# Eight convolution output slots instead of four, and the mix added in place in its load slots

## The edit

`gst` gets four more slots, laid over the buffer `yst`, so that a step writes slots 0 to 3 and the next one slots 4 to 7. The mix's sum is written over the loaded `y` in `xr`, and is stored from there; each of its four slots has its own semaphore `out_done`. A slot is loaded again only when its store has landed, and that load is issued one step later than before. Phase D waits for the stores of the mix as well before it loads its first data.

```diff
+GST = 8
+        gst += [yst2[:, i * OUT3:(i + 1) * OUT3] for i in range(4)]
...
-        g_out = [sem(f"g_out{s}") for s in range(4)]
+        g_out = [sem(f"g_out{s}") for s in range(GST)]
+        out_done = [sem(f"out_done{s}") for s in range(XSLOTS)]
...
-            def load_y(n, j, s):
-                sp.wait_ge(x_used, n * XQ + j * 4 + (NCH + 1 + s))
+            def load_y(n, j, s, free):
+                if free:
+                    sp.wait_ge(out_done[s], (n - 1) * OI + j * 16)
+                else:
+                    sp.wait_ge(x_used, n * XQ + j * 4 + (NCH + 1 + s))
...
-                             .rearrange("n h p x -> p (n h) x"), yst[s % 2]).then_inc(y_out[s % 2], 16)
+                             .rearrange("n h p x -> p (n h) x"), xr[s]).then_inc(out_done[s], 16)
...
-            def mix_group(n, j, s, more):
+            def mix_group(n, j, s, first, more):
                 store_out(n, j, s)
+                if s or not first:
+                    if s == 0 or more:
+                        load_y(n, j + (1 if s else 0), (s + 3) % 4, True)
                 if more:
-                    load_y(n, j + 1, s)
                     if s % 2:
...
             def conv_group(n, j, g, slots):
                 for s in slots:
                     sp.wait_ge(conv_out, n * P + j * 16 + (4 * g + s + 1 + CR))
-                    sp.dma_start(g_dram[...], gst[s]).then_inc(g_out[s], 16)
+                    sp.dma_start(g_dram[...], gst[4 * (g % 2) + s]).then_inc(g_out[4 * (g % 2) + s], 16)
...
             def phase_d(n):
-                for s in range(4):
-                    sp.wait_ge(g_out[s], n * (16 * P // 4) + 16 * (P // 4 + 1))
+                for s in range(GST):
+                    sp.wait_ge(g_out[s], n * GI + 16 * (P // GST + 1))
+                if not isinstance(n, int):
+                    for s in range(XSLOTS):
+                        sp.wait_ge(out_done[s], (n - 1) * OI + OI)
...
@@ ScalarE, conv_block
-                        act.wait_ge(g_out[s], n * (16 * P // 4) + jj * 128 + (i * 64 + 16 * (g + 1)))
-                        S.copy(gst[s]..., conv_groups(ps[s][:, 0:OUT3]))
+                        slot = 4 * (g % 2) + s
+                        act.wait_ge(g_out[slot], n * GI + jj * 64 + (i * 32 + 16 * (g // 2 + 1)))
+                        S.copy(gst[slot]..., conv_groups(ps[s][:, 0:OUT3]))
...
@@ VectorE, mix_add
-                dve.wait_ge(y_out[g % 2], (n - 1) * YI + j * 32 + (YI // 2 + 16 * (g // 2 + 1)))
                 for h in range(KH):
-                    ins = V.tensor_tensor(yst[g % 2][:, h, :], ps[4 + h][:, :], xr[g][:, h, :], ALU.add)
+                    ins = V.tensor_tensor(xr[g][:, h, :], ps[4 + h][:, :], xr[g][:, h, :], ALU.add)
```

More of the change, by code:

```diff
@@ L244, in build @@
         XI1 = 16 * NCH // XSLOTS
-        YI = 16 * NCH
+        YI = 16 * NCH // 2
+        GI, OI = 16 * P // GST, 16 * NCH // XSLOTS
         J4 = NCH // 4
@@ L292, in phase_a @@
                     for i in range(2):
-                        sp.wait_ge(y_out[i], (n - 1) * YI + (YI // 2 + 16))
+                        sp.wait_ge(y_out[i], (n - 1) * YI + (YI + 16))
                         sp.sem_inc(passed["sp"], 1)
@@ L333, in store_out @@
                 sp.dma_start(out_d[bass.ds(n - 1, 1), :, :, bass.ds((j * 4 + s) * CHUNK, CHUNK)]
-                             .rearrange("n h p x -> p (n h) x"), yst[s % 2]).then_inc(y_out[s % 2], 16)
+                             .rearrange("n h p x -> p (n h) x"), xr[s]).then_inc(out_done[s], 16)
             def start_mix(n, gated):
                 for i in range(2):
-                    sp.wait_ge(y_out[i], (n - 1) * YI + (YI // 2 + 16))
+                    sp.wait_ge(y_out[i], (n - 1) * YI + (YI + 16))
                     sp.sem_inc(passed["sp"], 1)
                 for s in range(2):
-                    load_y(n, 0, s)
+                    load_y(n, 0, s, False)
                 sp.wait_ge(l_dve, (n - 1) * LD + LD)
@@ L368, in conv_group @@
                     sp.wait_ge(conv_out, n * P + j * 16 + (4 * g + s + 1 + CR))
-                    sp.dma_start(g_dram[bass.ds(j * 16 + (4 * g + s), 1)].rearrange("c x y h f -> (c x y) (h f)"), gst[s])\
-                        .then_inc(g_out[s], 16)
+                    sp.dma_start(g_dram[bass.ds(j * 16 + (4 * g + s), 1)].rearrange("c x y h f -> (c x y) (h f)"),
+                                 gst[4 * (g % 2) + s])\
+                        .then_inc(g_out[4 * (g % 2) + s], 16)
             def phase_c(n, mix):
@@ L374, in phase_c, with groups @@
                     start_mix(n, True)
-                def groups(j, g, before):
+                def groups(j, g, before, first=False):
                     conv_group(n, j, g, (0, 1))
                     if mix and before:
-                        mix_group(n, j if g else j - 1, (g + 3) % 4, before > 1)
+                        mix_group(n, j if g else j - 1, (g + 3) % 4, first, before > 1)
                     conv_group(n, j, g, (2, 3))
                 for g in range(4):
-                    groups(0, g, 2 if g else 0)
+                    groups(0, g, 2 if g else 0, g < 2)
                 with sp.Fori(1, J4 - 1) as j:
@@ L389, in phase_c @@
                     if g == 1:
-                        for s in range(4):
-                            sp.wait_ge(g_out[s], n * (16 * P // 4) + 16 * (EARLY // 4 + 1))
+                        for s in range(GST):
+                            sp.wait_ge(g_out[s], n * GI + 16 * (EARLY // GST + 1))
                             sp.sem_inc(passed["sp"], 1)
@@ L395, in phase_c @@
                 if mix:
-                    mix_group(n, J4 - 1, 3, False)
+                    mix_group(n, J4 - 1, 3, False, False)
             def phase_d(n):
-                for s in range(4):
-                    sp.wait_ge(g_out[s], n * (16 * P // 4) + 16 * (P // 4 + 1))
+                for s in range(GST):
+                    sp.wait_ge(g_out[s], n * GI + 16 * (P // GST + 1))
+                    sp.sem_inc(passed["sp"], 1)
+                if not isinstance(n, int):
+                    for s in range(XSLOTS):
+                        sp.wait_ge(out_done[s], (n - 1) * OI + OI)
+                        sp.sem_inc(passed["sp"], 1)
                 sp.wait_ge(x_used, n * XQ + (CX + 2 * NCH))
@@ L456, in _ @@
             start_mix(B, False)
-            with sp.Fori(0, J4 - 1) as j:
+            for g in range(4):
+                mix_group(B, 0, g, True, True)
+            with sp.Fori(1, J4 - 1) as j:
                 for g in range(4):
-                    mix_group(B, j, g, True)
+                    mix_group(B, j, g, False, True)
             for g in range(4):
-                mix_group(B, J4 - 1, g, False)
-            for s in range(2):
-                sp.wait_ge(y_out[s], 16 + B * YI)
+                mix_group(B, J4 - 1, g, False, False)
+            for s in range(XSLOTS):
+                sp.wait_ge(out_done[s], B * OI)
         @block.gpsimd
@@ L600, in conv_block @@
                         act.wait_ge(conv_ready, n * P + jj * (2 * CB) + (i * CB + 4 * g + s + 1 + CY))
-                        act.wait_ge(g_out[s], n * (16 * P // 4) + jj * 128 + (i * 64 + 16 * (g + 1)))
-                        S.copy(gst[s].rearrange("p (g e s) -> p g e s", e=2, g=GROUPS), conv_groups(ps[s][:, 0:OUT3]))\
+                        slot = 4 * (g % 2) + s
+                        act.wait_ge(g_out[slot], n * GI + jj * 64 + (i * 32 + 16 * (g // 2 + 1)))
+                        S.copy(gst[slot].rearrange("p (g e s) -> p g e s", e=2, g=GROUPS), conv_groups(ps[s][:, 0:OUT3]))\
                             .then_inc(conv_out, 1)
@@ L936, in project_out @@
                                   ps[4 + s % 2][:, 0:ROWS * M].rearrange("p (y m) -> p y m", y=ROWS)).then_inc(xp_out, 1)
+                for s in range(4, GST):
+                    dve.wait_ge(g_out[s], n * GI + 16 * (P // GST + 1))
+                    dve.sem_inc(passed["dve"], 1)
                 block_sum(0, 0)
```

## The computation

```python
# layer 0, for each image
h    = einsum(x, pw1_w) + pw1_b                  # 1x1 convolution, 256 -> 256
mask = top 128 of 256 channels by a small gate on mean(h)
h    = relu(h);  offsets = tanh(mean(h) @ off_w.T + off_b)
sel  = (h * mask)[:, :128]
outs = depthwise 3x3, 5x5, 7x7 of sel, with taps scaled and shifted by offsets
y    = einsum(concat(outs), pw_w[:, :384]) + pw_b + x
# layer 1, for each image
p    = einsum(y, w_in)                           # 256 -> 16 maps
f    = fft2(p); hist = histogram over angle of |f|; two peaks -> gain
e    = ifft2(f * gain).real
out  = y + einsum(e, w_out)                      # 16 -> 256, "the mix"
```

## The kernel as it stood

| quantity | value |
|---|---|
| median time of 3 runs | 4759.99 us (4758.89 to 4765.35) |
| time of the profiled execution | 4754.21 us |
| its span | 4752.4 us |
| TensorE matmul busy | 4119.8 us (87%) |
| VectorE busy | 2855.4 us (60%) |
| ScalarE busy | 2555.5 us (54%) |
| GpSimd busy | 1471.2 us (31%) |
| HBM read, written | 666.27 MB, 478.15 MB |
| mean granted clock | 0.94 |

### Its profile

The page is one execution under the profiler, slowest core; times in us unless marked ns, Lnnn a source line. Parts: engine busy times, 40 slices in busy tenths (PEclk is TensorE's granted clock), DMA queues, the critical chain, the costliest instruction groups (busy, mean ns, idle before and its releaser), DMA issues.

```text
span 4752.4 us, 104321 instructions
## 1 busy us (share of the span) xinstructions
PE 4119.8 (87%) x31008; PEld 2881.2 (61%) x31008; DVE 2855.4 (60%) x5691; ACT 2555.5 (54%) x4265; POOL 1471.2 (31%) x1416
## 2 busy tenths in 40 slices
PE   7789978899788997889978999789997899978973
PEld 4676656666576655666566565665656656566650
DVE  5872479625795257842679427793368823787233
ACT  5674556545565455654656546564465644565420
POOL 1345113350143502334024440334303252122520
PEclk9899989999899998999989999899998999989985
DMA  5369649995499955998569984799747997489948
GB/s 164 115 215 333 224 115 309 321 327 184 135 314 330 321 166 159 309 332 293 168 182 315 333 294 141 210 313 329 267 143 229 315 332 249 132 256 313 335 166 296
DMA packets 869375, 1186.36 MB, mean 250 GB/s; under 512 B 122622, under 2 KB 519343, under 8 KB 869072
## 3 DMA queue, kind: packets, MB, share of 16 engines
q1 hardware_dynamic: 819920, 1144.61, 72.6%
q0 software_dynamic: 49152, 37.87, 3.8%
HBM read 666.27 MB, written 478.15 MB: 241 GB/s over the span
## 4 chain that ended last, share of the span: by engine, by line
PE 52%; DVE 15%; issue 10%; DMA 10%; SPq 7%; ACT 4%; DVEq 0%; ACTq 0%
PE ps L1316 21%; PE ps L1326 9%; DMA conv_out<-work 8%; PE ps L1175 5%; DVE work L872 4%; PE ps L1263 4%; SPq L369 3%; PE ps L1159 3%; DVE work L877 2%; DVE work L723 2%; ACT side L575 2%; PE ps L1164 2%; PE ps L1182 2%; ACT work L602 1%; PE ps L1171 1%
## 5 line engine op out<-in xcount | busy, mean ns | idle before, releaser
L1263 PE MATMUL ps<-work,arena 128*128 128x384 f16 x3072 | 1056.1, 344 | 188.9 <-DVE work L877 127.8
L929 DVE SCALAR_TENSOR_TENSOR yst<-ps,xr 128x512 f32<-128x512 f32 x512 | 329.7, 686 | 1053.6 <-PE ps L1316 1050.5
L478 POOL DMA_DIRECT2D ends<-arena x384 | 209.7, 548 | 2117.4 <-DVE arena L732 1214.9
L1263 PE MATMUL ps<-work,side 128*128 128x224 f16 x3072 | 812.8, 265 | 14.5 <-ACT side L575 13.5
L1316 PE MATMUL ps<-work,pwh 128*128 128x512 f16 x3072 | 755.2, 383 | 70.8 <-issue 70.7
L602 ACT COPY work<-ps 128x384 f32<-128x384 f32 x1024 | 469.0, 483 | 577.2 <-DMA conv_out<-work 425.9
L1263 PE MATMUL ps<-work,ends 128*128 128x192 f16 x3072 | 769.9, 251 | 0.0
L872 DVE TENSOR_TENSOR work<-work,k_mask 128x2304 f16<-128x2304 f16 x512 | 691.2, 1350 | 4.4 <-PE ps L1263 0.7
L1263 PEld LDWEIGHTS ps<-work,arena 128*128 (+1 forms) x3072 | 443.9, 144 | 330.1 <-issue 298.0
L513 POOL TENSOR_TENSOR work<-work 128x1536 f16<-128x1536 f32 x128 | 397.0, 3102 | 633.4 <-ACT work L627 633.4
L1316 PEld LDWEIGHTS ps<-work,pwh 128*128 128x128 f16 x3072 | 303.6, 104 | 384.0 <-issue 84.4
(11 more groups left out here) (197 smaller groups left out, 6422.2 us busy)
## 6 DMA issues: line engine op xcount, KB each, us to landing
xr<-in_x SPq DMA_DIRECT2D x512, 512.0 KB, 7.3
conv_out<-work SPq DMA_DIRECT2D x1024, 192.0 KB, 4.1
block_out<-yst SPq DMA_DIRECT2D x256, 512.0 KB, 5.8
xr<-block_out SPq DMA_DIRECT2D x256, 512.0 KB, 5.7
out<-yst SPq DMA_DIRECT2D x256, 512.0 KB, 4.4
arena<-conv_out SPq DMA_DIRECT2D x128, 768.0 KB, 8.1
work<-conv_out SPq DMA_DIRECT2D x120, 768.0 KB, 7.9
work<-in_onehot SPq DMA_DIRECT2D x40, 585.0 KB, 4.5
```

The lines of the kernel that those rows point to most:

```text
L929: ins = V.scalar_tensor_tensor(out=yst[g][:, h, :], in0=ps[2 * g + h][:, :], scalar=1.0 / (PW1_SCALE * PW_SCALE), in1=xr[s][:, h, :], op0= ...
L1263: return T.matmul(out, lhs, rhs, start=start, stop=stop, skip_group_check=True)
```

## A guess before measuring

The prediction took the DMA engines, busy 0.99 of the time at 312 GB/s in phase C, to limit the gain from removed waits. From 4760 us, -42 for waits and +10 for phase D's start gave 4728 us, range 4670 to 4775.

## Timing with the edit

The kernel now needs 1.3% less time.

The changed kernel took 4701.3 us (median of 4 runs, 4688.81 to 4705.87) beside 4759.44 us for the kernel before (4757.54 to 4765.35). The ratio is 0.9872, with a 95% interval of 0.985 to 0.9893: 58 us faster. The profiled execution took 4705.87 us, with a span of 4704.1 us.

A forecast was written before the change was run, and what follows sets the result against it.

The forecast's parts named there:

- the waits go round by VectorE: Phase C: blocked ScalarE delays VectorE's low-taps copy (13.4 us), the banded table comes late, and TensorE waits 16.6 us.
- The direct way: Phase C: TensorE waiting itself for ScalarE's copy into a slot; the prediction said it rarely does.
- only a third of the waits would be gained: Phase C: of at most 17.7 us per image, 6 us gained, 42 us in all, the DMA engines being busy.
- the mix's own store wait: Phase C: VectorE's 4.3 us per image waiting for a slot of the mix's store, to be removed by the change.
- The step to phase D: Phase D's first load waits for the mix's last store: about 1.5 us per image, 10 us in all.
- The last mix: The mix alone at the end: keeps its transfers in flight and should not move.
- The sum: Whole kernel: 4760 - 42 + 10 = 4728 us.
- The slower way: SyncE stands at the new store-landing wait, delaying convolution stores 0.2 us per step: about 4805 us; slower by over 0.2%: 0.22.

## Afterwards

### Why the prediction was right on the way and near on the total, and where its sum was off

**The main cause.** Four more slots for the convolution's results make the kernel faster. With four, ScalarE stood 426 us over the kernel waiting for a store to land, and came late with the copy that VectorE's low taps need; VectorE waited 103 us for that, almost all within phase C, and TensorE waited for VectorE. With eight slots added alone, the mix untouched, these waits are 18 us and 10 us, phase C falls from 199.9 to 187.3 us in each of seven images, and the kernel takes 4669.8 us beside 4752.5. That is the whole gain and more.

**That the waits go round by VectorE: right.** The prediction traced ScalarE's wait through the low-taps copy to the banded table. In the changed kernel VectorE's wait for that copy fell by 90 us over the kernel (103.3 to 13.1 us), and phase C got 7 x 13.0 = 91 us shorter. VectorE's own work stayed at 179.8 us per phase C, in 199.9 us before and 186.9 us after. The direct way does not explain the gain: TensorE's own wait for ScalarE's copies did not fall, from 59.6 us over the kernel to 28.8 + 45.5 = 74.3 us. These are readings of the traces; no run moves the low-taps copy by itself.

**That only a third of the waits would be gained: wrong.** The prediction took 17.7 us per image as the most to be had, and a third of it as the gain, 6 us, since the DMA engines were busy 0.99 of the time at 312 GB/s. Phase C gained 13.0 us per image, three quarters, and about all of the 13.4 us that VectorE had waited for the low-taps copy. The share of 0.99 was no ceiling: the changed kernel moved the same bytes at 332 GB/s and a share of 1.02. With 256 KB less to load for each chunk of the mix, phase C got only 1.1 us shorter, at VectorE's 39.76 busy us in 40. What ended the gain was VectorE's own work. The Trainium skill, Perfetto Trace Analysis, section Identifying the Most-Contended Engine, states that occupancy is misleading for the 16 DMA engines. The traces agree: the share was 0.97 to 0.98 over a phase C that more slots then shortened by 13 us, and 1.00 to 1.01 over one that fewer bytes shortened by only 1.1 us.

**That the mix's own store wait was part of the gain: wrong.** The prediction counted 4.3 us per image for it within the 17.7. With the slots alone that wait stayed, at 49.0 us over the kernel (43.5 before), and phase C was only 0.4 us longer than in the changed kernel. With the sum in place alone and four slots, phase C did not shorten (200.8 us), and the kernel was slower, 4771.4 us beside 4752.5.

**The step to phase D: the wait was sized about right, and a larger one was left out.** The prediction gave 1.5 us per image to phase D's new wait for the last store of the mix. SyncE stood there for 6.7 us over seven images, 1 us each. But the step got longer by 4.3 us per image, 30 us in all: the wait for the convolution's own last stores, which the prediction left as it was, rose from 12.8 to 32.0 us over the kernel. It takes both parts of the change: with four slots and the sum in place the step was 3.7 us, with eight slots and the mix untouched 3.5 us, beside 2.6 before and 7.0 with both. With phase D's wait for the mix moved to each slot's own load, the step was 4.8 us, 15 us less over the kernel, and the total 11 to 18 us less, which is near the spread of the runs. Why the last convolution stores land later stays open.

**The last mix: wrong.** It was to keep its pace, and took 7.9 us longer in the profiled execution. The two other runs with the whole `y` and the sum in place show this too, 115.7 us with four slots and 115.6 us with phase D's waits moved, beside 110.0 before; the slots alone do not (110.1). A load of `y` now waits for a store's landing, and SyncE stood at that for 34.7 us in the last mix. The loads of the enhanced maps stand behind it in SyncE's order, and TensorE's wait for them in the last mix rose from 45.2 to 54.3 us. The link fits the trace, but no run moved those loads alone.

**The sum.** The prediction's -42 + 10 gave 4728 us. The terms measured in the profiled executions are -91 for phase C, +30 for the step, +8 for the last mix, and +6 between phase D and the next phase C that no run explains, -48 together with the rest of the span. The medians say -58, as the profiled execution of the changed kernel was the slowest of its four. The gain was put too low by 49 us, and the costs by about 34. That these misses have opposite signs is luck, and it is why 4701 us lies within the range of 4670 to 4775.

**The slower way** did not occur. It had SyncE standing at the new wait for a store's landing and holding back the convolution's stores. Ahead of the last mix, SyncE stood at that wait for only 1.3 us in all, and ScalarE's waits for its stores in one phase C fell from 55.8 to 10.2 us.

### What to carry to other kernels

When an engine waits for a slot, follow who needs its next instruction: here the wait sat on ScalarE, the price was paid by VectorE and TensorE two steps on, and VectorE's wait (103 us) foretold the gain better than ScalarE's (426 us). Do not cut a gain down because the DMA engines' busy share is near one; ask which engine is at its own work's floor, and test it with fewer bytes. When memory for new slots is borrowed from a neighbour's buffer, count what the neighbour loses at the seams, where a wait in an in-order queue holds back everything behind it: with borrowed memory, and the sum in place that this asks for, the kernel took 4701 us here, with free memory 4670 us.

### What the runs showed of the hardware

The DMA share of the profile can go above one, and a share near one left rate unused. Over the seven phases C with a mix it was 0.97 to 0.98 at 309 to 314 GB/s with four slots, 1.00 to 1.01 at 326 to 332 GB/s with eight slots and the sum in place, and 0.91 to 0.92 at 293 to 295 GB/s with the loads of half of `y` left out, the last two at nearly the same length of the phase (186.9 and 185.8 us). At 0.98, then, some 5% of the rate was still to be had. The landing time of a 192 KB store within phase C, in the median from 1300 to 1400 us, was 4.7 us with four slots, 4.8 to 5.0 us with eight, and 3.3 to 3.6 us with the fewer bytes.
